# Re-ordered entrance to the expert loop: projections, casts, gather slots and a panel copy change places

**Profile.** How to read it: one execution, slowest core, us unless ns; L and a number is a source line. 1 busy time by engine, 2 the same in 40 slices (tenths; PEclk the granted TensorE clock), 3 DMA queues, 4 the chain that set the end, 5 groups by cost and what they waited for, 6 DMA issues and landing times.

```text
span 239.3 us, 4978 instructions
## 1 busy us (share of the span) xinstructions
PE 220.7 (92%) x1656; PEld 120.5 (50%) x1656; DVE 175.9 (73%) x408; ACT 195.4 (82%) x372; POOL 188.6 (79%) x201
## 2 busy tenths in 40 slices
PE   8999699999999999998999899999988999999963
PEld 3954589999999999983321111211111131131302
DVE  1779648788897687776667868776797787878652
ACT  2497779966667677778999899999999999999950
POOL 7660588888887766995999999999899999999700
PEclk9979979999999999999999999999999999999995
DMA  6998214673247545605950147610475001001011
GB/s 197 467 416 313 75 45 171 244 259 109 72 120 215 151 121 150 192 27 166 249 127 22 33 101 200 171 39 22 132 197 154 14 0 48 0 0 48 1 44 51
DMA packets 18765, 30.88 MB, mean 129 GB/s; under 512 B 3104, under 2 KB 15296, under 8 KB 18480
## 3 DMA queue, kind: packets, MB, share of 16 engines
q1 hardware_dynamic: 16128, 25.61, 32.9%
q0 software_dynamic: 2272, 4.66, 7.9%
q10 hardware_dynamic: 336, 0.25, 0.4%
HBM read 13.27 MB, written 4.65 MB: 75 GB/s over the span
## 4 chain that ended last, share of the span: by engine, by line
PE 52%; ACT 25%; DVE 10%; issue 8%; DMA 4%; SPq 1%
ACT shared L1062 24%; PE ps L769 15%; PE ps L780 15%; PE ps L863 8%; PE ps L837 5%; DMA x_sb<-x_tiles 3%; DVE ps L1324 2%; PE ps L758 2%; DVE qT_sb L1341 2%; PE ps L874 2%; PE ps L680 2%; DMA shared<-xn_scr,source_i 1%; PE ps L700 1%; PE ps L895 1%; PE ps L671 1%
## 5 line engine op out<-in xcount | busy, mean ns | idle before, releaser
L1062 ACT ACTIVATE shared<-ps 128x1024 f32<-128x1024 f32 x128 | 119.1, 1075 | 3.3 <-DVE ps L1324 2.9
L1324 DVE TENSOR_TENSOR ps<-ps,mend_sb 128x256 f32<-128x256 f32 (+1 forms) x128 | 69.5, 561 | 29.1 <-PE ps L837 27.2
L863 PE MATMUL ps<-shared,v_sb 128*18 128x512 f32 x512 | 67.4, 598 | 0.6 <-ACT shared L1062 0.6
L409 POOL DMA_INDIRECT shared<-xn_scr,source_i x39 | 49.2, 1261 | 21.9 <-DVE source_i L1163 9.5
L1025 ACT ACTIVATE shared<-ps,shared 128x128 f32<-128x128 f32 x156 | 44.6, 369 | 18.5 <-PE ps L769 16.7
L837 PE MATMUL ps<-stacked 64*128 64x512 bf16 x256 | 49.2, 386 | 8.9 <-ACT shared L1062 4.0
L837 PEld LDWEIGHTS ps<-stacked 64*128 64x128 bf16 x256 | 12.2, 93 | 77.4 <-ACT shared L1062 72.1
L769 PE MATMUL ps<-shared 128*128 128x128 f32 x312 | 42.2, 279 | 0.2 <-issue 0.2
L1181 DVE COPY shared<-panels 128x1156 f32 x37 | 34.1, 921 | 10.3 <-DVE y_rows L1247 5.6
L780 PE MATMUL ps<-shared 128*128 128x128 f32 x312 | 41.4, 276 | 0.0
L769 PEld LDWEIGHTS ps<-shared 128*128 128x128 f32 x312 | 39.1, 196 | 2.0 <-issue 1.0
(11 more groups left out here) (182 smaller groups left out, 243.6 us busy)
## 6 DMA issues: line engine op xcount, KB each, us to landing
panels<-weights SPq DMA_DIRECT2D x1, 4624.0 KB, 17.7
stacked<-parts SPq DMA_DIRECT2D x36, 128.0 KB, 3.3
stacked<-early SPq DMA_DIRECT2D x36, 128.0 KB, 3.2
stacked<-stacked SPq DMA_DIRECT2D x4, 768.0 KB, 4.1
y_scr<-y_rows SPq DMA_DIRECT2D x19, 128.0 KB
x_sb<-x_tiles SPq DMA_DIRECT2D x4, 256.0 KB, 4.7
xn_scr<-x_sb SPq DMA_DIRECT2D x2, 512.0 KB, 6.0
panels<-x_tiles SPq DMA_DIRECT2D x1, 1024.0 KB
```

Of the source, the lines that this page charges most:

```text
L409: nc.gpsimd.indirect_dma_start(x_rows[:, i % X_SLOTS, :], None, xn_scr, bass.IndirectOffsetOnAxis(ap=source_i[:, i:i + 1], axis=0)).then_i ...
L863: last = nc.tensor.matmul(ps[32 * g:32 * g + 2 * VW, out_bank(round), :], v_flat[:, at:at + 2 * VW], probs_fast[:, duo % DUO_SLOTS, g // 2 ...
L1062: nc.scalar.activation(probs_fast[:, duo % DUO_SLOTS, couple, :, :], ps[:, score_bank(n):score_bank(n) + 2, :], ACT.Exp).then_inc(fast_pro ...
L1324: nc.vector.tensor_tensor(both, both, mend_sb[:, mends].unsqueeze(1).to_broadcast([P, 2, mends.stop - mends.start]), ALU.mult).then_inc(fa ...
```

**Timings so far.**

| what | value |
|---|---|
| time, median of 3 (lowest to highest) | 241.21 us (240.38 to 241.77) |
| the profiled execution: its time, its span | 240.92 us, 239.3 us |
| TensorE matmul (PE) busy | 220.7 us, 92% |
| ScalarE (ACT) busy | 195.4 us, 82% |
| VectorE (DVE) busy | 175.9 us, 73% |
| GpSimd (POOL) busy | 188.6 us, 79% |
| chain that ended last | PE 52%, ACT 25%, DVE 10%, issue 8%, DMA 4% |
| ScalarE's copy of one turned tile, L1032 | 281 ns, 39 times |
| VectorE's copy of one panel, L1181 | 921 ns, 37 times |
| one exponential of the attention, L1062 | 1075 ns, 128 times |

**Reference program.**

```
xn = layernorm(x)
q, k, v = xn @ Wq, xn @ Wk, xn @ Wv
latent = (k + v) @ W_down_kv
scores = heads(q) @ heads(latent @ W_up_k).T * scale * decay(|i - j|)
attn = softmax(scores) @ heads(latent @ W_up_v) @ Wo

logits = xn @ Wr.T + br                       # top 2 of 8, softmax weights cw
ffn = sum_e cw_e * (gelu(xn @ W1[e].T + b1[e]) @ W2[e].T + b2[e])
return x + attn + layernorm(ffn + xn) * ln_w + ln_b
```

**Modification.**

- The gathered tokens have eight slots instead of four.
- The projections of the last batch stand ahead of the expert loop, behind the values, and not in its first two turns.
- Panel one is copied by VectorE behind the first values, and not by ScalarE.
- Of the first batch's split, the four casts to bf16 of the right side and the keys are made by ScalarE in turns 5, 8, 14 and 17; GpSimd keeps the six other steps, behind gathers 6, 9, 13, 15, 18 and 22. ScalarE's eight squares are spread around these casts.
- Six products that nobody reads stand in front of the last projections on TensorE.

```diff
@@ -57,7 +57,7 @@
 Y_PAIRS = (WORK + 1) // 2
 PANEL = 2 * F + D + FC
 VW = HD + 1
-X_SLOTS = 4
+X_SLOTS = 8
 
 ROUNDER = 1.5 * 2.0 ** 30
 HALF_TILE = (P - 1) / 2
@@ -313,7 +313,7 @@
             return RIGHT if tile < QT // 2 else LEFT
 
 
-        IDLE = (10, 3)
+        IDLE = (10, 3, 0, 6)
 
         QK_BANKS = ((4, 5), (6, 7), (2, 3), (6, 7))
         V_BANKS = (4, 5)
@@ -326,10 +326,12 @@
         router_ps = ps[:, 6, 0:EXPERTS]
 
 
-        SQUARES_AT, NORMS_AT, JOIN_AT, CHECK_AT, FLAG_AT = 1, (8, 11), (15, 18, 21), 24, 27
+        SQUARES_AT = (1, 2, 3, 4, 6, 7, 9, 10)
+        NORMS_AT, JOIN_AT, CHECK_AT, FLAG_AT = (8, 11), (15, 18, 21), 24, 27
         LEFT_AT = (2, 17, 24, 31)
         LEFT_STEPS = (0, 1, 3, 4, 6)
-        FIRST_SPLIT_AT = 4
+        FIRST_SPLIT = {6: 0, 9: 2, 13: 4, 15: 5, 18: 7, 22: 9}
+        CASTS_AT = {5: (RIGHT, 0), 8: (RIGHT, 1), 14: (KEYS, 0), 17: (KEYS, 1)}
         Y_BANKS = (6, 7)
 
         block = ctx.enter_context(nc.Block())
@@ -408,9 +410,8 @@
                     pool.wait_ge(xT_psum, i - X_SLOTS + 1)
                 nc.gpsimd.indirect_dma_start(x_rows[:, i % X_SLOTS, :], None, xn_scr,
                                              bass.IndirectOffsetOnAxis(ap=source_i[:, i:i + 1], axis=0)).then_inc(x_tile_in[i % X_SLOTS], 16)
-                step, odd = divmod(i - FIRST_SPLIT_AT, 2)
-                if 0 <= step < SPLIT_STEPS and not odd:
-                    split_step(0, step)
+                if i in FIRST_SPLIT:
+                    split_step(0, FIRST_SPLIT[i])
 
             def gather(b, n):
                 t, c = b * QT + n // TOP, n % TOP
@@ -748,6 +749,7 @@
             last.then_inc(source_psum, 1)
             values(0)
             values(1)
+            project(B - 1)
 
             def turn_places(i):
                 pe.wait_ge(x_tile_in[i % X_SLOTS], 16 * (i // X_SLOTS + 1))
@@ -787,8 +789,6 @@
                     widen(n - 1)
                 if n < WORK:
                     turn_places(n)
-                if n < 2:
-                    project(B - 1, (n,))
                 if n > 2:
                     widen(n - 1)
                 if 2 <= n < WORK - 1:
@@ -889,6 +889,7 @@
                         value_part(*VALUE_PARTS[n])
                     if n in PROJECT_PARTS:
                         project_part(*PROJECT_PARTS[n])
+                idle_products(IDLE[3])
                 for half in range(2):
                     pe.wait_ge(attnT_ready, 2 * B - 1 + half)
                     for t in (2 * half, 2 * half + 1):
@@ -1011,6 +1012,11 @@
             act.wait_ge(owners_ready, 1)
             act.wait_ge(weights_in, 16)
 
+            def cast_part(kind, part):
+
+                act.wait_ge(pool_step, 2 * (kind == KEYS) + part + 1)
+                nc.scalar.copy(parts[0][:, kind, part, :], folded[:]).then_inc(parts_ready[kind], 1)
+
             def load_panel(i):
                 e = act.value_load(owner[0:1, i:i + 1], min_val=0, max_val=EXPERTS - 1)
                 nc.scalar.copy(panel[:, i:i + 1, :], panels[:, bass.ds(e, 1), :]).then_inc(panel_ready, 1)
@@ -1032,12 +1038,13 @@
                 nc.scalar.copy(x_cols[:, i % 2, :], ps[:, 4 + i % 2, 0:P]).then_inc(xT_read, 1)
 
             keep_tokens(0)
-            load_panel(1)
             for i in range(1, WORK):
                 keep_tokens(i)
                 widened(i - 1)
-                if 0 <= i - SQUARES_AT < 2 * B:
-                    square_row(i - SQUARES_AT)
+                if i in SQUARES_AT:
+                    square_row(SQUARES_AT.index(i))
+                if i in CASTS_AT:
+                    cast_part(*CASTS_AT[i])
             widened(WORK - 1)
             act.wait_ge(gap_ready, 1)
             nc.scalar.activation(top[:, 5, :], top[:, 4, :], ACT.Exp).then_inc(gap_exp, 1)
@@ -1175,9 +1182,8 @@
                 e = v.value_load(owner[0:1, i:i + 1], min_val=0, max_val=EXPERTS - 1)
                 if i >= 4:
                     v.wait_ge(y_read, i - 3)
-                else:
-
-                    v.wait_ge(panel_ready, 2)
+                elif i == 1:
+                    v.wait_ge(panel_ready, 1)
                 nc.vector.tensor_copy(panel[:, i % 4:i % 4 + 1, :], panels[:, bass.ds(e, 1), :]).then_inc(panel_ready, 1)
 
             then(nc.vector.tensor_scalar(slot_f[:], parts_b[:, 1, :], 1.0 / P, None, ALU.mult))
@@ -1195,6 +1201,7 @@
 
             keep_values(0)
             keep_values(1)
+            load_panel(1)
             keep_rows(3)
 
             def keep_value_part(b, half):
```

**Estimate beforehand.** TensorE was taken to set the pace while the experts run. From 241.2 us, 1.9 off at the loop's entrance and 0.7 at the end gave 238.6 us, range 237.3 to 240.2.

**Outcome.** New time over old: 1.0058, so slower.

The changed kernel takes 242.29 us (median of 9, 241.76 to 243.31) against 240.79 us (median of 9) for the kernel before: a ratio of 1.0058, 95% interval 1.0037 to 1.0078. It is slower by 0.6%, where a gain of 1% was forecast. The profiled execution of the changed kernel, 241.76 us, is its fastest; its span is 240.1 us against 239.3 us, so the traces show 0.8 us of the 1.5 between the medians.

What follows compares the result with a forecast made beforehand.

Steps and rivals of the forecast that it cites:

- The step that failed: Expert loop: TensorE, busy 20.00 of 20.00 us, sets the pace; casts, wider split steps and eight slots take nothing off.
- The entrance: Ahead of the expert loop: last batch's projections moved into TensorE's 1.91 us idle time; net gain 1.9 us.
- Filling the idle time: Loop entrance: projections need about 2 x 1.04 us, fill the idle time, run over by 0.2; 2.6 us off.
- the higher clock: Loop entrance: with TensorE kept busy, the granted clock, 0.56 after the idle time, rises; some 0.9 us more off.
- newly exposed waits: Loop entrance: ScalarE's copies of the first two turned tiles and the first Gelu, formerly hidden by projections, cost about 1.5 us.
- The end: Last projections, 2.08 us at clock 0.51: six products in the idle time hold the clock; 1.0 us, counted as 0.7.
- The attention: Between the expert loop and the end: should only shift, with no gain or loss.
- The way to slower: Expert loop: ScalarE casts wait for late GpSimd steps, delaying TensorE; four stalls over 1 us give 243 us; slower 0.05.

**Why the prediction was wrong.**

**The main cause** of the slowdown is the eight slots for gathered tokens. With four slots alone put back the kernel took 240.73 us instead of 242.29, a ratio to the kernel before of 0.9969 instead of 1.0058: 2.1 us. The slots let GpSimd finish its gathers early and begin the second batch's split of queries and keys at 92.10 us instead of 97.35, under VectorE's last copies of weight panels, one of which each expert tile needs. These copies wait for GpSimd's tensor operations: a copy of 0.76 us took 1.28 to 1.63, TensorE waited 1.25 us for the last panel, and the stretch from TensorE's turn of gathered tile 22 to the attention's first scores grew by 1.85 us, from 33.99 to 35.83. With four slots it was 34.06. With eight slots, but that split held back until 36 tiles were turned, it was 34.34, and the kernel took 241.29 us. So the early split alone accounts for 1.1 of the 2.1 us by the medians. Of the other 1.0 the two traces show 0.6 (80.82 us from the first gather to the first scores with the split held back, 80.21 with four slots); the rest stays open.

**The step that failed** was the first: that TensorE sets the pace of the expert loop, so that casts, spacing and slots take nothing off and need only not delay it. The window that it rested on, 20.00 us busy of 20.00, shows that nothing was late before; it does not show by how much. VectorE was busy 16.8 of the same 20 us, panels were ready 0.6 to 2.4 us ahead of their use from panel 3 to 36, and a single copy that fell on a GpSimd operation was longer by up to 1.0 us before and up to 1.5 in the changed kernel. The eight slots were counted as free, as TensorE never waits for gathers behind the first tile; that they also set when GpSimd turns to its next work was not asked.

**The entrance**, where the last batch's projections were to fill TensorE's idle time ahead of the loop, came out near its size but not by its terms. Filling the idle time was put at 2.6 us, the higher clock at 0.9, newly exposed waits at -1.5; these add up to 2.0, written as 1.9. Counted from GpSimd's first gather, the first narrowing started 2.2 us earlier than before. The exposed waits were two of 0.35 us on TensorE, with the widenings behind them taking 1.00 us each from start to next instruction and not the 0.89 reckoned with (the 1.92 us set against that 0.89 was a length; later widenings are 1.06 us long). And in the one trace with the projections alone put back, the granted clock was 1.00 at the same place and the first narrowing still came 1.6 us earlier than before: there 1.6 of the 2.2 us go with the clock and 0.6 with the place of the projections, where 0.9 and 1.1 had been reckoned. That the sum fits is in part luck. That kernel took 1.9 us longer than the changed one by the ratios, while its trace, of its fastest run, is 0.5 us longer from the first gather to the end; why the others took more stays open.

**That gain did not last**, which the sum had no term for, and this is the larger part of why the kernel, even with four slots, took 240.73 us and not the forecast 238.6. At the turn of tile 13 TensorE was 2.42 us ahead of the kernel before, at tile 17 only 0.37: the panels 12 and 15 came 0.9 and 0.7 us late. Panel 12's copy waits for GpSimd's fold of the keys, which runs at 52.0 us in both kernels, and is ready at 53.9 us in both. Relieving VectorE alone, by norm steps of 64 columns instead of 512 (the rest of that check was left out), removed the later of the two waits and 1.1 us. Together with the held-back split it gave 240.16 us and no more; in that trace TensorE waited 0.54 us for a gathered tile and 0.53 us for the last panel. GpSimd and VectorE stand close behind TensorE in this stage, so little of a 2.4 us head start was kept. In the traces of the changed kernel and its variants panel 12 was late wherever TensorE, counted from the first gather, led by 1.77 us or more at tile 13, and in time wherever it led by 1.47 or less.

**The end**, where six products were to hold the clock for the last projections, was put at 0.7 us and gave 0.73 between the two traces: from the last outputs to the end of the span 8.63 us became 7.90, as the projections ran at a granted clock of 1.00, not 0.51, and took 1.16 us, not 2.08. In the traces of six variants with the same products the stretch is 8.01 to 8.26 us, so the gain is 0.4 to 0.7 us, and no run leaves out these products alone. What the clock is worth to the whole time is open too. Among the executions of the kernel before that were timed beside these variants, six had a mean granted clock of 0.992 or more and took 240.97 us in the median; fifteen had 0.978 or less and took 240.99. The low stretches at entrance and end of the traced run lower its mean, 0.974, by about 0.018 (an estimate from its windows), so the six can hardly have had either, and were no faster.

**The attention** was forecast only to shift, and did: 124.32 us from first scores to last outputs before, 124.31 after.

**The way to slower** that was named, ScalarE's casts waiting for late GpSimd steps and holding up TensorE, was the wrong one; that its 243 us lie close to the measured time is luck. With casts and spacing undone the kernel took 242.96 us, no less. The one such wait in the trace ran the other way, GpSimd 0.92 us for a cast.

**What to carry to other kernels.**

An engine that shows no idle time says who sets the pace, not how much slack the others have: before changing who does what, list for each buffer when it is ready and when it is wanted. A deeper queue of slots does not only hide waits; it frees its producer earlier, so ask what the producer does next and whose operations that will hold up. Where the profile names a releaser that had long been done, look for the copy that ended 0.1 us before.

**What the runs showed of the hardware.**

- A copy of 128 x 1156 fp32 within SBUF on VectorE takes 0.76 us alone. In all eight traces every such copy of more than 1.02 us ended 0.61 to 0.64 us behind the end of a GpSimd tensor operation, at up to 2.53 us in all. The copy at 51.62 us was recorded 0.37 us ahead of GpSimd's fold and still ended behind it, so the recorded start does not tell which of the two waits.
- GpSimd waits in its turn: its fold of the first batch's keys took 1.27 us in the changed kernel, that of the second batch's 1.58 us (98.61 to 100.19 us), and it ended 1.13 us behind a panel copy that ran from 97.77 to 99.06.
- With the projections put back, TensorE idled 1.96 us ahead of the first turn, as in the kernel before (1.91 us). But in that trace the granted clock stayed at 1.00, and the projections took 1.03 and 1.02 us where they had taken 1.80 and 1.04. The same idle time did not cost the same clock in both traces; what decides it is not shown here.

```profile
28.80:31.00 2.20, 1.82 (x11) 1.34 (x12) 1.43 (x3) 0.59 (x2) 1.66 (x2) 1.00 0.20 48
```
